# Later weight loads on ScalarE's queue, a new order at three layer borders, and a block that ends without GpSimd's drain

**Profile.** One profiled execution on the slowest core, in us unless ns is written; L12 is line 12 of the kernel. 1 busy time (PEld: TensorE's weight loads), 2 busy tenths in 40 slices (PEclk: granted clock), 3 DMA queues, 4 the chain that ended last, 5 costly groups with the idle time before them and its releaser, 6 DMA issues.

```text
span 878.5 us, 16090 instructions
## 1 busy us (share of the span) xinstructions
PE 703.7 (80%) x5728; PEld 522.5 (59%) x5728; DVE 676.3 (77%) x1802; ACT 472.1 (54%) x939; POOL 464.5 (53%) x487
## 2 busy tenths in 40 slices
PE   2576987868887598888858888876569999999995
PEld 1255765656666476776625545543447778777773
DVE  4565775848786498788778999998557988989874
ACT  4334554535546344544526666664355677776664
POOL 7434554535646465655743455554155666665554
PEclk9688998989998889999979999998688999999997
DMA  5415323632300111221100000000213355335450
GB/s 146 91 28 113 65 53 75 114 82 55 75 5 3 49 50 49 79 69 50 49 1 0 1 1 0 1 1 0 76 54 111 128 188 194 116 146 187 138 187 25
DMA packets 40640, 62.73 MB, mean 71 GB/s; under 512 B 7976, under 2 KB 32184, under 8 KB 37488
## 3 DMA queue, kind: packets, MB, share of 16 engines
q1 hardware_dynamic: 40560, 61.71, 24.7%
HBM read 46.24 MB, written 2.47 MB: 55 GB/s over the span
## 4 chain that ended last, share of the span: by engine, by line
PE 35%; DVE 25%; POOL 11%; issue 11%; SPq 8%; ACT 6%; DMA 3%; POOLq 0%; ACTq 0%; DVEq 0%
PE bank L1462 6%; SPq L2189 4%; POOL re_weighed_low L1336 3%; SPq L236 3%; PE bank L880 3%; PE bank L882 2%; PE bank L881 2%; DMA at_q_rows<-at_max_partsT 2%; DVE sw_gated L1177 2%; PE bank L1946 2%; PE bank L482 2%; PE bank L487 2%; DVE re_weighed_low L1332 2%; PE bank L513 2%; DVE at_neg_max L621 2%
## 5 line engine op out<-in xcount | busy, mean ns | idle before, releaser
L283 POOL TENSOR_SCALAR_AFFINE_SELECT at_probs<-at_probs 128x512 f32<-128x512 f32 x128 | 81.5, 638 | 120.4 <-ACT at_probs L385 119.2
L621 DVE TENSOR_REDUCE at_neg_max<-bank 128x4 f32<-128x512 f32 x128 | 86.1, 685 | 71.8 <-PE bank L487 70.7
L1336 POOL TENSOR_TENSOR re_weighed_low<-re_weighed,re_weighed_high 128x512 fp32r<-128x512 f32 x64 | 87.8, 1372 | 83.4 <-ACT re_weighed_high L1397 70.1
L385 ACT ACTIVATE at_probs<-bank 128x512 f32<-128x512 f32 x128 | 75.7, 594 | 104.4 <-PE bank L513 104.2
L1521 DVE SCALAR_TENSOR_TENSOR re_weighed<-bank,b,re_coefs 128x512 f32<-128x512 f32 x120 | 88.0, 744 | 17.6 <-PE bank L882 17.2
L1397 ACT ACTIVATE re_weighed_high<-re_weighed 128x512 fp32r<-128x512 f32 x128 | 77.6, 627 | 13.2 <-DVE re_weighed L1521 10.8
L513 PE MATMUL bank<-at_q_rows,at_k_rows 128*128 128x128 bf16 x512 | 51.8, 228 | 19.7 <-DMA at_q_rows<-at_max_partsT 19.1
L1392 ACT ACTIVATE re_weighed<-re_weighed 128x512 f32<-128x512 f32 x64 | 40.3, 630 | 46.3 <-DVE re_weighed L1521 46.3
L1028 POOL TENSOR_TENSOR sw_weighed<-sw_hidden,sw_coefs 128x512 f32<-128x512 f32 x32 | 41.2, 1289 | 42.1 <-DVE sw_hidden L1187 39.6
L482 PE MATMUL bank<-at_mask,ident_bf 128*128 128x512 bf16 x128 | 52.8, 413 | 11.6 <-DVE at_neg_max L621 8.0
L1332 DVE SCALAR_TENSOR_TENSOR re_weighed_low<-re_weighed,re_weighed_high 128x512 fp32r<-128x512 f32 x64 | 61.8, 966 | 0.2 <-ACT re_weighed_high L1397 0.2
(11 more groups left out here) (301 smaller groups left out, 1973.0 us busy)
## 6 DMA issues: line engine op xcount, KB each, us to landing
re_coefs<-rer_coefs_kept SPq DMA_DIRECT2D x24, 1280.0 KB, 7.0
sw_coefs<-swr_coefs_kept SPq DMA_DIRECT2D x64, 128.0 KB, 2.9
at_q_rows<-at_q SPq DMA_DIRECT2D x48, 128.0 KB
at_k_rows<-at_k SPq DMA_DIRECT2D x48, 128.0 KB
out<-x_tokens SPq DMA_DIRECT2D x8, 256.0 KB, 2.5
w<-in_L_ffn_eW SPq DMA_DIRECT2D x2, 960.0 KB
at_q_rows<-at_max_partsT SPq DMA_DIRECT2D x48, 8.0 KB, 2.2
x_tokens<-in_L_attn_x SPq DMA_DIRECT2D x1, 256.0 KB, 3.0
```

The lines of the kernel that those rows point to most:

```text
L283: pool.affine_select(out=slot, in_=slot, compare_op=ALU.is_ge, fill=0.0, base=0, pattern=[[0, GROUP], [1, P]], channel_multiplier=-1)\
L385: act.activation(probs[:, n % PROBS, :], key_bank[u % 2][:, :], ACT.Exp, scale=SCALE)\
L621: dve.tensor_reduce(neg_max[:, t, g * GROUP:(g + 1) * GROUP], score_bank[u % 2][:, :].rearrange("p (j k) -> p j k", k=P), AX.X, ALU.max, n ...
L1336: low = engine.tensor_tensor(weighed_low[:, s, :], weighed[:, i % HIDDEN, :], weighed_high[:, s, :].bitcast(FP32), ALU.subtract)
```

**Starting point.**

- median of three runs: 884.6 us (879.15 to 887.02)
- profiled execution: 880.19 us, span 878.5 us
- busy: TensorE, VectorE, ScalarE, GpSimd: 80%, 77%, 54%, 53%
- TensorE's granted clock, whole span: 0.922
- TensorE busy in 100 to 125 us and in 125 to 150 us: 22.45 us, 17.89 us
- ScalarE busy in 125 to 150 us: 10.99 us
- the four low-bits subtractions of GpSimd in the chain, from 283.00 us: 0.43, 0.01, 1.27, 1.23 us
- DMA issue of SyncE at L2189 in the chain of the whole span: 4%

**Computes.**

```python
# x: 8 x 512 tokens x 128 channels, float32
x = x + _layernorm(_L0_attn_ref(_layernorm(x), W_qkv, W_proj, b_proj))
#   blocks of 128 tokens, 16 heads of 8 channels, causal softmax
x = x + _layernorm(_L0_ffn_ref(_layernorm(x), router, ...))
#   8 SwiGLU experts of 64 and a shared one of 128; top 2 of the router's softmax
x = x + _layernorm(_L1_attn_ref(_layernorm(x), ...))
#   RWKV: token shift, k, v, r, scan of (aa, bb, pp) over 512 tokens, then
#   x = x + rwkv @ Wo.T ; kf = square(relu(xk2 @ Wk.T)) ; x + sigmoid(r) * (kf @ Wv.T)
x = x + _layernorm(_L1_ffn_ref(_layernorm(x), router_W, ...))
#   15 ReLU experts of 128 and a shared one; top 3
```

**Patch.** The loads of the RWKV and ReLU weights (28 transfers) are begun by ScalarE, one after every second unit of attention blocks 1 to 4, and no longer by SyncE after the spreads of blocks 2 and 3. The SwiGLU weights are split into high and low bits a block earlier, and the router's steps in the last block stand at other units. At the border of SwiGLU and RWKV the last down projection, its moments, its power and its apply come after the first projections, the first recurrence, the past sums and a move. At the border of RWKV and ReLU the router's exponents, choice and coefficients, the second normalization and the splitting of weights take other places, and the last apply and addition go into the first sequence of the ReLU experts. The block is opened with `no_gpsimd_drain=True`.

```diff
 # attention: sync
-            if b == 2:
-                load_last(sp)
-            if b == 3:
-                load_last_2(sp)
 # attention: gpsimd
-                if b == SEQS - 1 and u == 7:
+                if b == SEQS - 2 and u in (8, 10, 12, 14):
+                    sw.low_bits(pool, u // 2 - 4)
+                if b == SEQS - 1 and u == 12:
                     r.split_x(pool, 0, 0)
-                if b == SEQS - 1 and u == 9:
-                    sw.low_bits(pool)
 # attention: scalar
                 exps(b, u)
+                if b >= 1 and u % 2 == 1:
+                    later_loads(act, (b - 1) * HALF + u // 2)
...
-                if b == SEQS - 1 and u == 3:
+                if b == SEQS - 2 and u == 6:
+                    sw.high_bits(act)
+                if b == SEQS - 1 and u == 5:
                     r.normalize(act, 0, first=True)
-                if b == SEQS - 1 and u == 5:
+                if b == SEQS - 1 and u == 8:
                     r.move_xT(act, 0, 0)
-                if b == SEQS - 1 and u == 6:
-                    sw.high_bits(act)
-                if b == SEQS - 1 and u == 8:
+                if b == SEQS - 1 and u == 10:
                     r.exponents(act, 0)
-                if b == SEQS - 1 and u == 11:
+                if b == SEQS - 1 and u == 12:
                     r.normalize(act, 1)
-                if b == SEQS - 1 and u == 13:
+                if b == SEQS - 1 and u == 15:
                     r.move_coef(act, 0, 0)
 # attention: tensor: r.move_x at u 7 (was 5), r.take_logits at 9 (was 7), r.move_parts at 14 (was 13)
 # relu experts: gpsimd
+                if first and i == 5:
+                    before.last_add(pool)
 # relu experts: scalar
+                if first and i == 3:
+                    before.last_apply(act)
 # rwkv: gpsimd
             if after == 1:
                 r.split_x(pool, 0, 0)
-            if after == 0:
                 r.norm.take_power(pool, 1)
...
-        before.last_power(pool)
         past(0, 0)
         past(0, 1)
+        before.last_power(pool)
...
         norm_3.take_power(pool, SEQS - 1)
-        add(SEQS - 1)
+
+    def last_add(pool):
+        pool.wait_ge(yn_done, 4 * SEQS)
+        xs_ = x[:, bass.ds(4 * (SEQS - 1), TILES), :]
+        pool.tensor_tensor(xs_, xs_, yn[:, :, :], ALU.add).then_inc(x_added, 1)
+
+    def last_apply(act):
+        act.wait_ge(x_added, SEQS - 1)
+        norm_3.apply(act, SEQS - 1, lambda t: yn[:, t, :], lambda t: out3[(SEQS - 1) % 2][:, t, :])
 # rwkv: scalar
-                if b == SEQS - 2 and f == 0:
-                    r.exponents(act, 0)
+                if b == SEQS - 1 and f == 1:
+                    act.wait_ge(front.filled, 3)
+                    r.move_coef(act, 0, 0)
...
-            if after == 0:
-                act.wait_ge(front.filled, 3)
-                r.move_coef(act, 0, 0)
...
             if after == 0:
-                next_stage().second_high(act)
+                r.normalize(act, 1)
...
+            if after == 1:
+                r.exponents(act, 0)
+                next_stage().second_high(act)
...
-        gate_r(0)
...
             exponent(0, n)
+        gate_r(0)
+        first.move_xT(act, 1)
         before.last_apply(act)
-        first.move_xT(act, 1)
...
-        r.normalize(act, 1)
-        apply_3(SEQS - 1)
 # rwkv: tensor
-            if after == 0:
-                r.move_parts(pe, 0)
             move_x1(b)
...
             if after == 1:
                 r.take_logits(pe, 0)
+            if after == 0:
+                r.move_parts(pe, 0)
             ffn(b)
...
         project_k(0)
-        before.last_down(pe)
         pe.wait_ge(before.hidden_done, before.hiddens)
         project_vr(0)
+        before.last_down(pe)
 # rwkv: vector
             if after == 0:
-                r.take_moments(dve, 1)
+                r.choose(dve, 0)
             add_ffn(b)
-            if after == 1:
-                r.choose(dve, 0)
...
+            if after == 1:
+                r.take_moments(dve, 1)
...
+        recurrence(0)
         before.last_moments(dve)
         first.take_moments(dve, 2)
-        recurrence(0)
 # the whole
+        later = [(item, weights_1a) for item in items_1a] + [(item, weights_1f) for item in items_1f]
+
+        def later_loads(queue, n):
+
+            for (dst, src), done in later[n:n + 1]:
+                queue.dma_start(dst, src).then_inc(done, 16)
...
-        with nc.Block() as block:
+        with nc.Block(no_gpsimd_drain=True) as block:
```

More of the change, by code:

```diff
@@ L123, in attention_layer @@
                     weights_loaded, weights_count, constants, constants_count,
-                    fill_constants, load_first, load_next, load_last, load_last_2, sw):
+                    fill_constants, load_first, load_next, later_loads, sw):
     HEADS, D = 16, 8
@@ L575, in body @@
                     weigh(b - 1, UNITS - 2)
-                if b == SEQS - 1 and u == 5:
+                if b == SEQS - 1 and u == 7:
                     r.move_x(pe, 0, first=True)
-                if b == SEQS - 1 and u == 7:
+                if b == SEQS - 1 and u == 9:
                     r.take_logits(pe, 0)
-                if b == SEQS - 1 and u == 13:
+                if b == SEQS - 1 and u == 14:
                     r.move_parts(pe, 0)
@@ L961, in high_bits, with low_bits @@
         high_bits(act, self.weights, self.high, self.high_done)
-    def low_bits(self, pool):
-        low_bits(pool, self.weights, self.high, self.low, self.high_done, self.low_done)
+    def low_bits(self, pool, i):
+        n = list(self.high)[i]
+        low_bits(pool, self.weights, {n: self.high[n]}, self.low, self.high_done, self.low_done, before=i)
 def swiglu_experts_layer(nc, area, ctx, banks, x, x_added, minus_half, w, sw, before,
@@ L2144, in rwkv_layer @@
     return stage(sync=sync, gpsimd=gpsimd, scalar=scalar, tensor=tensor, vector=vector, nexts=nexts,
-                 tanh_g_done=tanh_g_done, out3_done=out3_done, x_added=x_added)
+                 last_add=last_add, last_apply=last_apply, tanh_g_done=tanh_g_done, out3_done=out3_done, x_added=x_added)
 INPUTS = ['L0_attn_x', 'L0_attn_W_qkv', 'L0_attn_W_proj', 'L0_attn_b_proj', 'L0_ffn_router', 'L0_ffn_experts_gate',
@@ L2302, in sandwich_kernel @@
                              w_qkv, w_proj, b_proj, weights_0a, 16 * len(items_0a), constants, 6, fill_constants,
-                             load_first, load_next, load_last, load_last_2, sw)
+                             load_first, load_next, later_loads, sw)
         experts = swiglu_experts_layer(nc, sw_area, ctx, banks, x, added[1], minus_half, w0, sw, at, prepare_rwkv,
```

**Estimate beforehand.** The prediction took the kernel to be bound by hand-overs between engines inside blocks and at layer borders. Its terms summed to 28 us, 884.6 - 28 = 856.6; as borders rarely pay in full, it said 860 us, range 846 to 875.

**After the run.** The kernel now needs 3.1% less time.

The changed kernel takes 856.4 us (855.5 to 857.7, four runs) against 883.9 us before (879.2 to 887.0, four runs): a ratio of 0.9694, with a 95% interval of 0.9648 to 0.9741, or 27.5 us between the medians. The profiled execution took 857.16 us with a span of 855.4 us. The pair of traces shows 23.1 us of span, since the profiled execution of before (880.19 us) lies at the low end of its runs.

The account below looks back on a forecast made before the run.

Parts of the forecast that it names:

- the term of the weight loads: Attention's block openings: stalls of 8 and 5 us go, ScalarE pays for issuing the loads; net 10 us saved.
- RWKV to ReLU experts: Border of these layers: router waits of ScalarE and TensorE go, last block and next layer start earlier; 10 us saved.
- SwiGLU to RWKV: Border of these layers: last down projection and receptance gate leave the way to the first recurrence; 4 us saved.
- End of attention: Attention's end: low bits move into a block with room, ScalarE asks for router's logits later; 4 us saved.
- The drain at the end: End of the kernel: the drain gives nothing, or 1 us.
- The rival: Attention's exponentials' loop: ScalarE's issues block some 24 us against 13 us won, about 896 us; chance of slower 0.04.

**Why the prediction was right, and where its terms were off.**

The forecast was 860 us from a sum of 856.6 us; the kernel takes 856.4 us. The direction and the two main mechanisms were right. That the sum came so near is partly chance: the term of the weight loads was too small by 2 to 6 us, the other three too large by 1 to 3 us each, and the errors cancel.

**The main cause is the place of the later weight loads in SyncE's queue.** Each attention block opens only when a small transfer of row maxima lands, and the 28 loads of the later layers' weights stood in front of that transfer in the queue of two blocks. With only these loads moved to ScalarE the kernel before went from 882.6 to 866.5 us. With only these put back the changed kernel (856.4 us, measured again 858.8 us) took 870.4 us, and TensorE's waits for the rows were again 5.07 and 7.11 us instead of 0.87 and 1.30. It is the order and not the queue: left on SyncE, but begun after the transfer, the same loads gave 867.8 us. The prediction took 10 us for it, 13 us of stalls less 3 us for ScalarE's issuing. That term was mis-sized: putting the loads elsewhere is worth 12 to 16 us by these runs. The two blocks with the stalls took 69.5 us before, 54.8 us with SyncE issuing behind the transfer, and 56.4 to 56.7 us in the four traces with ScalarE issuing. By these figures the stalls cost 14.7 us, not 13, and ScalarE's issuing some 1.8 us, not 3. TensorE's two waits make 12.0 us of the stalls (4.94 and 7.08). The rest goes with its clock: idle for 4.9 us before the first of them ended, it then worked for 3.6 us at a granted clock of 0.50 (1.2 GHz), where it is 1.00 after the change. The products up to the next transposition of maxima took 1.6 us longer there, and 1.1 us longer after the second stall, where the clock was at 0.50 too. The Trainium skill (DMA: Bandwidth & Descriptors, "Issuing engines are not separate DMA queues") says that transfers begun by any engine run on the same 16 DMA engines, and that another issuing engine saves only the time to begin them. These runs agree: 866.5 us with ScalarE beginning the loads, 867.8 us with SyncE.

**RWKV to ReLU experts: 10 us predicted, 8.7 us seen.** ScalarE had waited 7.70 us for the router's shifted logits between two squares, and TensorE 7.08 us for ScalarE. With only the exponents moved behind the squares the kernel before went from 882.6 to 875.4 us, and the stretch from the last reciprocal of RWKV to its last output from 35.4 to 28.5 us, all that the whole change gives there. The other moves at this border shorten the way to the first summed output of the ReLU experts by 1.8 us (43.9 to 42.1), which appears with the whole new order and not with the exponents alone. The prediction feared that the coefficient loads which the last addition releases, now later, would cost some of this back; nothing of it shows in that stretch.

**SwiGLU to RWKV: 4 us predicted, 1.3 us seen.** From the SwiGLU addition to RWKV's first reciprocal it takes 13.9 us instead of 15.2. The prediction took the last down projection off the way to the first recurrence, and counted on SwiGLU's last normalization, now later, having slack. The first step came true: the first recurrence does start 4.0 us earlier in its stage (from the SwiGLU addition to it 10.4 us before, 6.4 after). The second failed. The moments of that normalization and of the next front had stood in a wait of VectorE, which still waited 2.97 us after them, and now stand, 3.3 us of them, between the recurrence and the output. With them behind the output the reciprocal came 4.8 us after the recurrence's start instead of 7.5, but then the sum after it waited 2.90 us for the last SwiGLU addition, and nothing was won. The work had slack in neither place.

**End of attention: 4 us predicted, about 2 us seen.** The stretch from the bias of block 5's output to that of block 7's took 41.6 to 43.0 us in the four profiled executions without these edits and 40.2 to 41.4 us in the four with them, 1.8 us between the means. The prediction counted the low bits' 2.9 us of GpSimd, which stood on the chain, and the later request for the router's logits as won in full. No run held these edits alone, so which wait took the other half stays open.

**The drain at the end: nothing or 1 us predicted, nothing seen.** From the start of the last addition to the end of the span it takes 4.0 us before and 4.1 after, and from the span to the whole execution 1.7 us (880.19 less 878.5) and 1.8 us (857.16 less 855.4). The end without the drain was not run by itself.

**The rival,** that ScalarE's issues block as long as SyncE's and cost 24 us in the exponentials' loop, did not come: the 28 issues took 15.9 us of ScalarE's queue in the trace, 26 of them 0.33 to 0.48 us each. The other two, 2.88 and 4.01 us, did hold ScalarE.

**What to carry to other kernels.**

Read a queue as an in-order engine: a prefetch that is needed hundreds of microseconds later can stall the kernel when it stands before a small transfer that the next block waits for (here 24.6 us of issuing cost 12 to 16 us), and the same queue serves if the prefetch goes behind it. A router's step that waits for another engine belongs behind the work that a third engine is waiting for: one moved call gave 7.2 us. Work moved off a chain wants a wait of its own engine to stand in; here 3.3 us of moments, moved out of one, reappeared further down the same engine's order.

**What the runs showed of the hardware that was not expected.**

**An issue behind a load of many short pieces held its engine.** On SyncE's queue before, the 64 KB load behind the first 960 KB expert weights, which the trace shows in packets of 512 bytes, took 7.38 us to issue. The usual price was 0.43 us, also behind a 256 KB load in packets of 2 KB. Whether the number of packets, the bytes or what else was in flight decides was not tried. On ScalarE, after the change, its queue (ACTq) and the engine's next instruction:

```profile
167.97 4.01 ACTq L2261 DMA_DIRECT2D w<-in_L_ffn_sW  x1
172.03 0.49 ACT L118 ACTIVATE at_y<-at_y,at_norm_out_shift,at_norm_out_rstd 128x128 f32<-128x128 f32 x1 [3.31 <-issue]
```

Little of that reached the end: the two blocks around these loads took 56.6 us with the loads alone on ScalarE and 54.8 us with them on SyncE behind the transfer of maxima.

**VectorE stood still for a whole GpSimd instruction, and whether it did was decided by less than 2 us of order.** The timeline of after, then of before:

```profile
304.25 4.52 POOL L931 TENSOR_TENSOR low_w<-w,high_w 128x2048 fp32r<-128x2048 f32 x1 [0.66 <-ACT high_w L924]
304.30 4.56 DVE L1586 TENSOR_SCALAR share_wv<-rwkv_wv,mix_rest 128x128 f32<-128x128 f32 x1
```

```profile
319.21 0.28 DVE L1583 TENSOR_SCALAR share_wv<-rwkv_wv,mix_rest 128x128 f32<-128x128 f32 x1
...
320.35 4.55 POOL L933 TENSOR_TENSOR low_w<-w,high_w 128x2048 fp32r<-128x2048 f32 x1 [1.86 <-ACT high_w L926]
```

The same VectorE instruction took 0.28 us ahead of GpSimd's and 4.56 us when it met it. This is why the start of SwiGLU, from attention's last addition to the first apply, took 35.2 us after the change against 33.6 before. It is no effect of the edits there: the two met in five of the eight profiled executions, among them the kernel before with only the exponents moved and with only the loads put behind the transfer of maxima, whose code at that place is unchanged; the stretch took 35.2 us in each of the five and 33.5 to 33.6 us in the other three. The Trainium skill (SBUF — State Buffer, "Who interferes with whom") says that a VectorE instruction in a two-port mode, which `tensor_scalar` can enter, shares a pair of ports with GpSimd: whoever issues first holds the pair for the whole instruction, and the other blocks. This trace agrees in time, 4.56 us beside 4.52; it does not show the mode.
